# Gated cross-attention and MoE layer on eight cores: gate logits on VectorE, experts late in the down stage

### What does this kernel compute?

```python
h0 = layernorm(x)                                 # 256 x 1024, x after the attention half
logits = h0 @ gate_w                              # 256 x 8
routing_weights, _ = top_k(logits, 2)
h = relu(h0 @ up_w) ** 2                          # 256 x 2048
shared_out = h @ down_w                           # 256 x 1024
x_latent = h0 @ fc1_w                             # 256 x 512
expert_out = x_latent @ expert_w                  # 256 x 512
moe_out = expert_out * sum(routing_weights, axis=-1, keepdims=True)
routed_out = moe_out @ fc2_w                      # 256 x 1024
out = x + tanh(g_ffn) * layernorm(shared_out + routed_out, ln_gamma, ln_beta)
```

### What was edited?

The gate matmuls, the logit transposes and the broadcast by a matmul are gone. Instead eight DMAs of 512 KB put the whole gate matrix into every partition (gate_bc, 32 KB each). After the last up unit, ScalarE copies the normalised rows into four PSUM banks (steps xnP), and VectorE multiplies each bank with each expert's weights and adds up, 32 instructions in all, with the gate weights read at a step of eight floats. The routing sum then scales the two tiles of latent rows, which are kept in a tile of their own. The latent transposes stand ahead of down unit 15 and the four expert tiles behind it; fc2's four chunks come last in the down stage, bank by bank. The order of the weight units follows, two units more have places of their own in the freed memory of gate_bc, and the split of the expert tiles reads PSUM instead of SBUF.

```diff
@@ -55,12 +55,15 @@
 U_Q = U_KV + KC
 U_O = U_Q + OT
 U_FC1 = U_O + OT
-U_UP0 = U_FC1 + KC // FC1_KC
-U_EXP = U_UP0 + 2
-U_UP2 = U_EXP + LT // 2
-U_DOWN = U_UP2 + UT - 2
-UNITS = U_DOWN + DC
-UNIT_UP = [U_UP0, U_UP0 + 1] + [U_UP2 + j for j in range(UT - 2)]
+U_UP = U_FC1 + KC // FC1_KC
+U_DOWN = U_UP + UT
+LAT_AT = 15
+DOWN_A = 16
+U_EXP = U_DOWN + DOWN_A
+U_DOWN_B = U_EXP + LT // 2
+UNITS = U_DOWN_B + DC - DOWN_A
+UNIT_DOWN = [c + (U_DOWN if c < DOWN_A else U_DOWN_B - DOWN_A) for c in range(DC)]
+GATE_PARTS = 8
 STAGES = 4
 RING = 4
 HELD = {"o": 5, "down": 4}
@@ -118,10 +121,11 @@
     s += [("oL", 0, 0, last), ("oL", 0, 1, last), ("oL", 1, 0, last), ("oL", 1, 1, last[:2])]
     s += [("ln2T", 0, 0), ("ln2T", 0, 1), ("oL", 1, 1, last[2:])]
 
-    s += [("fc1", 0, 0), ("ln2T", 1, 0), ("ln2T", 1, 1), ("fc1", 0, 1), ("lat", 0), ("fc1", 1, 0), ("gate",)]
-    s += [("latT", 0), ("fc1", 1, 1), ("gateT",), ("lat", 1), ("up", 0), ("latT", 1), ("rbc",), ("up", 1)]
-    s += [("exp", j) for j in range(LT)] + [("up", j) for j in range(2, UT)]
-    s += [("down", c) for c in range(DC - HELD["down"])]
+    s += [("fc1", 0, 0), ("ln2T", 1, 0), ("ln2T", 1, 1), ("fc1", 0, 1), ("lat", 0), ("fc1", 1, 0), ("fc1", 1, 1), ("lat", 1)]
+    s += [("up", j) for j in range(UT)] + [("xnP", tt, h) for tt in range(TT) for h in range(2)]
+    s += [("down", c) for c in range(LAT_AT)] + [("latT", tt) for tt in range(TT)]
+    s += [("down", c) for c in range(LAT_AT, DOWN_A)] + [("exp", j) for j in range(LT)]
+    s += [("down", c) for c in range(DOWN_A, DC - HELD["down"])]
     s += [("downL", tt, h, held("down", DC)) for tt in range(TT) for h in range(2)]
     return s
 
@@ -195,7 +199,7 @@
         jobs += list(RIDERS.get(s, {}).values())
     lanes = {"kA": (0, 1, 2), "vA": (3, 4), "ln1T": (5, 6), "kB": (5, 6, 0), "vB": (7, 1),
              "q": (5, 6, 5, 6) + (5, 2) * (OT // 2), "max": (3, 4), "score": (0, 1), "pv": (6, 7, 6, 7, 6, 5, 7, 5), "oR": (2, 3, 4, 6),
-             "ln2T": (0, 1, 6, 7), "gate": (2,), "gateT": (3,), "fc1": (5, 4), "latT": (0, 1), "rbc": (2,), "exp": (3, 4, 5, 0),
+             "ln2T": (0, 1, 6, 7), "fc1": (5, 4), "xnP": (7, 0, 1, 6), "latT": (7, 0), "exp": (1, 6, 7, 0),
              "up": (6, 7, 1), "downR": (2, 3, 4, 5)}
     plan, fills, turn = {}, {}, {}
     for j in jobs:
@@ -241,10 +245,10 @@
 KEYS_FIRST = range(U_KV + 1, U_KV + 6)
 
 EARLY = [U_O + 4, U_O + 5]
-EXTRA = [U_O + 6, U_O + 9, UNITS - 1]
-EXTRA_FREE = {U_O + 6: ("score", SLOTS - 3, KT - 1), U_O + 9: ("score", SLOTS - 1, KT - 1), UNITS - 1: ("exp", LT - 1)}
-
-RING_UNITS = [u for u in range(U_Q, UNITS) if u not in EXTRA + EARLY and not U_FC1 <= u < U_UP0]
+EXTRA = [U_O + 6, U_O + 9, UNITS - 4, UNITS - 3]
+EXTRA_FREE = {U_O + 6: ("score", SLOTS - 3, KT - 1), U_O + 9: ("score", SLOTS - 1, KT - 1)}
+
+RING_UNITS = [u for u in range(U_Q, UNITS) if u not in EXTRA + EARLY and not U_FC1 <= u < U_UP]
 RING_AT = {u: n for n, u in enumerate(RING_UNITS)}
 
 
...
@@ -253,6 +257,9 @@
 
 O_SPLITS = {("score", 5, 1): [3], ("score", 5, 3): [4], ("score", 6, 1): [5], ("score", 6, 3): [6],
             ("o", 1): [7], ("o", 2): [8], ("o", 3): [9, 10], ("o", 4): [11]}
+
+
+EXTRA_AT = {("down", DC - HELD["down"] - 2): [UNITS - 4], ("down", DC - HELD["down"] - 1): [UNITS - 3]}
 
 
 def split_plan():
@@ -267,26 +274,22 @@
         if s in O_SPLITS:
             plan[s] += [U_O + c for c in O_SPLITS[s]]
         elif u is not None and s[0] != "o":
-            plan[s] += ahead(u)
-        if s == ("down", DC - HELD["down"] - 1):
-            plan[s] += EXTRA[2:]
+            plan[s] += sorted(EXTRA_AT.get(s, []) + ahead(u))
         if s[0] == "oL" and s[1:3] in FC1_SPLITS:
             plan[s] += FC1_SPLITS[s[1:3]]
         elif s[0] == "oL" and s[3][-1] < OT - 1:
-            plan[s] += [U_UP0]
+            plan[s] += [U_UP]
         elif s == ("fc1", 0, 1):
 
-            plan[s] += [U_UP0 + 1, U_EXP]
+            plan[s] += [U_UP + 1, U_UP + 2]
     return plan
 
 
 SPLITS = split_plan()
 assert [u for s in STEPS for u in SPLITS[s]] == list(range(U_Q + RING - 1, UNITS)), SPLITS
 
-COUNTED = [U_O + c for c in range(OT - 1)] + [U_DOWN + c for c in range(DC - 1)]
+COUNTED = [U_O + c for c in range(OT - 1)] + UNIT_DOWN[:DC - 1]
 LO_POOL = [u for u in range(UNITS) if u not in LO_DVE]
-SPLIT_TILES = [s for s in STEPS if s[0] in ("exp", "up")]
-T_ORDER = {s: n for n, s in enumerate(SPLIT_TILES)}
 
 
 def layer_kernel(nc, x, ctxT, g_x, g_f, w_kv, w_q, w_o, w_fc1, w_exp, w_up, w_down, w_gate, gamma, beta, out):
@@ -327,11 +330,12 @@
         q_lo = [place(f"q_lo{b}", [P, GROUP, SEQ], F32R, r_q + 8 * K * b + 4 * K) for b in range(2)]
         lat_hi = place("lat_hi", [P, LT, SEQ], F32R, r_q)
         lat_lo = place("lat_lo", [P, LT, SEQ], F32R, r_q + 4 * K)
-        extra_hi = [place(f"extra_hi{n}", [P, DIM], F32R, r_q + 8 * K * n) for n in range(2)]
-        extra_lo = [place(f"extra_lo{n}", [P, DIM], F32R, r_q + 8 * K * n + 4 * K) for n in range(2)]
+        extra_at = [r_q, r_q + 8 * K, r_big, r_big + 8 * K]
+        extra_hi = [place(f"extra_hi{n}", [P, DIM], F32R, at) for n, at in enumerate(extra_at)]
+        extra_lo = [place(f"extra_lo{n}", [P, DIM], F32R, at + 4 * K) for n, at in enumerate(extra_at)]
         kv_st = place("kv_st", [P, KC - STAGES, KVW], F32, r_q)
-        fc1_hi = place("fc1_hi", [P, U_UP0 - U_FC1, DIM], F32R, r_kv)
-        fc1_lo = place("fc1_lo", [P, U_UP0 - U_FC1, DIM], F32R, r_kv + 16 * K)
+        fc1_hi = place("fc1_hi", [P, U_UP - U_FC1, DIM], F32R, r_kv)
+        fc1_lo = place("fc1_lo", [P, U_UP - U_FC1, DIM], F32R, r_kv + 16 * K)
         moe_hi = place("moe_hi", [P, LT, SEQ], F32R, r_q + 8 * K)
         moe_lo = place("moe_lo", [P, LT, SEQ], F32R, r_q + 12 * K)
         kvw_hi = place("kvw_hi", [P, KC, KVW], F32R, r_big)
@@ -340,8 +344,9 @@
         p_lo = place("p_lo", [P, PRING, 2 * SEQ], F32R, r_big + 12 * K)
         o32 = place("o32", [P, OT, SEQ], F32, r_big + 24 * K)
         t32 = place("t32", [P, TRING, 2 * SEQ], F32, r_big + 36 * K)
-        r_diag = place("r_diag", [P, SEQ], F32, r_big + 44 * K)
-        r_bc = place("r_bc", [P, SEQ], F32, r_big + 45 * K)
+        gate_bc = place("gate_bc", [P, P, KC, EXPERTS], F32, r_big)
+        products = place("products", [P, 2, HALF], F32, r_big + 32 * K)
+        lat_rows = place("lat_rows", [P, TT, LAT], F32, r_big + 44 * K)
         c_st = place("c_st", [P, KC, SEQ], F32, r_o)
         c_hi = place("c_hi", [P, KC, SEQ], F32R, r_o + 8 * K)
         c_lo = place("c_lo", [P, KC, SEQ], F32R, r_o + 16 * K)
...
...
@@ -529,10 +531,17 @@
             load_unit(6)
             load_unit(7)
             load_x(1)
-            sp.dma_start(gate_st[:, :, :], w_gate).then_inc(gate_loaded, 16)
             for u in range(U_Q, UNITS):
                 load_unit(u)
-                if u == U_EXP:
+                if U_FC1 <= u < U_FC1 + GATE_PARTS:
+
+                    if u == U_FC1:
+                        when_full(sp, ("pv", SLOTS - 1))
+                        sp.wait_ge(o_ready, KV - 1)
+                    part = slice((u - U_FC1) * P // GATE_PARTS, (u - U_FC1 + 1) * P // GATE_PARTS)
+                    sp.dma_start(gate_bc[:, part].rearrange("q p k e -> q (p k e)"),
+                                 w_gate[part].rearrange("p k e -> (p k e)").partition_broadcast(P)).then_inc(gate_loaded, 16)
+                if u == U_UP + 2:
 
                     when_full(sp, ("oR", TT - 1, 1))
                     sp.dma_start(gam[:, :], gamma.partition_broadcast(P)).then_inc(gb_loaded, 16)
@@ -551,13 +560,16 @@
 
             def split_w(u):
                 n = unit_dram(u)[1]
-                if u in EXTRA:
+                if u in EXTRA[2:]:
+
+                    when_read(act, ("xnP", TT - 1, 1))
+                elif u in EXTRA:
 
                     when_full(act, EXTRA_FREE[u])
                 elif u in EARLY:
 
                     when_full(act, ("q", KV - 1, HT - 1))
-                elif U_FC1 <= u < U_UP0:
+                elif U_FC1 <= u < U_UP:
 
                     when_full(act, ("pv", SLOTS - 1))
                 elif u >= U_Q + RING:
@@ -710,28 +720,31 @@
                 elif kind == "lat":
 
                     b = when_full(act, ("fc1", s[1]))
-                    copy(xn[:, 0, s[1] * LAT:(s[1] + 1) * LAT], bank[b][:, 0:LAT]).then_inc(read[b], 1)
+                    copy(lat_rows[:, s[1], :], bank[b][:, 0:LAT]).then_inc(read[b], 1)
                 elif kind == "latT":
                     b = when_full(act, s)
                     copy(lat_hi[:, :, s[1] * P:(s[1] + 1) * P],
                          bank[b][:, :].rearrange("p (k s) -> p k s", k=LT)).then_inc(lat_hi_done, 1)
-                elif kind == "rbc":
+                elif kind == "up":
+                    b, _ = BANK[s]
+                    act.wait_ge(sum_done, s[1] + 1)
+                    nc.scalar.activation(bank[b][:, 0:SEQ], t32[:, s[1] % TRING, 0:SEQ],
```

(227 more changed lines are left out.)

13 lines of the change are left out of this document (removed).

### What does the profiler show before the change?

One profiled execution on the slowest core, in us unless ns is written; L12 is line 12 of the kernel. 1 busy time (PEld: TensorE's weight loads), 2 busy tenths in 40 slices (PEclk: granted clock), 3 DMA queues, 4 the chain that ended last, 5 costly groups with the idle time before them and its releaser, 6 DMA issues.

```text
span 300.0 us, 4235 instructions; the slowest of 8 cores (296.0 to 300.0 us)
## 1 busy us (share of the span) xinstructions
PE 287.8 (96%) x1561; PEld 246.2 (82%) x1561; DVE 159.7 (53%) x288; ACT 170.0 (57%) x283; POOL 206.7 (69%) x113
## 2 busy tenths in 40 slices
PE   7889999999999999999999999999999999999990
PEld 7778999988988988778888877898888888888780
DVE  4337339674584976876464633597666500000375
ACT  3536697457768878988651571546656544344200
POOL 0267065769787799983979323497899899998600
PEclk9999999999999999999999999999999999999997
DMA  6997015531240141352356284154756768686003
GB/s 149 281 286 264 9 51 160 172 134 45 72 141 9 63 140 40 109 188 89 93 187 168 50 271 143 26 184 140 211 151 200 203 190 228 222 205 206 12 20 120
DMA packets 13508, 42.24 MB, mean 141 GB/s; under 512 B 1840, under 2 KB 3120, under 8 KB 13488
## 3 DMA queue, kind: packets, MB, share of 16 engines
q1 hardware_dynamic: 13200, 41.98, 46.9%
q10 hardware_dynamic: 288, 0.00, 0.0%
HBM read 40.93 MB, written 1.05 MB: 140 GB/s over the span
## 4 chain that ended last, share of the span: by engine, by line
PE 78%; ACT 5%; DMA 4%; POOL 4%; DVE 4%; SPq 2%; issue 1%; DVEq 0%; ACTq 0%
PE bank L1108 15%; PE bank L1110 14%; PE bank L1109 14%; PE bank L1114 10%; PE bank L1115 5%; DMA kv_st<-in_w_kv 4%; PE bank L1147 2%; PE bank L1338 2%; PE bank L1352 2%; PE bank L1339 2%; PE bank L1340 2%; PE bank L1353 2%; PE bank L1354 2%; POOL p_lo L742 2%; POOL w_lo L742 2%; ACT w_hi L550 1%
## 5 line engine op out<-in xcount | busy, mean ns | idle before, releaser
L742 POOL TENSOR_TENSOR w_lo<-w_st,w_hi 128x1024 fp32r<-128x1024 f32 x57 | 138.0, 2438 | 46.4 <-ACT w_hi L550 46.4
L550 ACT ACTIVATE w_hi<-w_st 128x1024 fp32r<-128x1024 f32 x57 | 59.6, 1052 | 22.8 <-PE bank L1110 16.1
L1114 PE MATMUL bank<-x_parts,w_hi 128*128 128x512 f32 x128 | 45.8, 402 | 0.0
L1115 PE MATMUL bank<-x_parts,w_lo 128*128 128x256 f32 x128 | 35.9, 281 | 0.0
L742 POOL TENSOR_TENSOR p_lo<-t,p_hi 128x512 fp32r<-128x512 f32 x24 | 30.7, 1292 | 4.3 <-ACT p_hi L683 4.2
L1114 PEld LDWEIGHTS bank<-x_parts,w_hi 128*128 128x128 f32 x128 | 24.1, 188 | 6.1 <-POOL w_lo L742 0.3
L1108 PE MATMUL bank<-x_parts,w_hi 128*128 128x256 f32 x96 | 27.4, 286 | 0.2 <-DVE k_lo L865 0.2
L1109 PE MATMUL bank<-x_parts,w_hi 128*128 128x256 f32 x96 | 27.1, 282 | 0.0
L1110 PE MATMUL bank<-x_parts,w_lo 128*128 128x256 f32 x96 | 27.1, 282 | 0.0
L952 DVE TENSOR_REDUCE row_max<-bank 128x1 f32<-128x512 f32 x32 | 21.6, 690 | 8.6 <-PE bank L1147 8.1
L1115 PEld LDWEIGHTS bank<-x_parts,w_lo 128*128 128x128 f32 x128 | 24.2, 189 | 0.0
(11 more groups left out here) (196 smaller groups left out, 712.1 us busy)
## 6 DMA issues: line engine op xcount, KB each, us to landing
w_st<-in_w_down SPq DMA_DIRECT2D x20, 512.0 KB, 4.7
w_st<-in_w_up SPq DMA_DIRECT2D x16, 512.0 KB, 4.2
w_st<-in_w_q SPq DMA_DIRECT2D x12, 512.0 KB, 4.2
w_st<-in_w_o SPq DMA_DIRECT2D x12, 512.0 KB, 3.4
w_st<-in_w_fc SPq DMA_DIRECT2D x4, 512.0 KB, 4.0
kv_st<-in_w_kv SPq DMA_DIRECT2D x4, 384.0 KB, 13.7
w_st<-in_w_kv SPq DMA_DIRECT2D x3, 384.0 KB, 8.9
rows<-in_x SPq DMA_DIRECT2D x2, 512.0 KB, 14.6
```

The costliest lines, as they stand in the source:

```text
L550: copy = lambda o, i_: nc.scalar.activation(o, i_, ACT.Copy)
L742: return nc.gpsimd.tensor_tensor(out_, x32, hi.bitcast(F32), ALU.subtract)
L1114: mm(bank_.rearrange("p (a s) -> p a s", a=2), w, parts, start=first, stop=False)
L1115: return mm(bank_[:, 0:SEQ], wl, parts[:, 0, :], start=False, stop=final)
```

### How long did it take before?

| | before |
|---|---|
| time, median of 3 runs | 300.02 us (299.44 to 300.23) |
| span of the profiled execution | 300.0 us (cores 296.0 to 300.0) |
| PE busy | 287.8 us (96%) |
| PEld busy | 246.2 us (82%) |
| POOL busy | 206.7 us (69%) |
| ACT busy | 170.0 us (57%) |
| DVE busy | 159.7 us (53%) |
| DMA | 42.24 MB, mean 141 GB/s |

### What happened to the run time?

The kernel now needs 2.1% more time.

The changed kernel takes 305.84 us (median; 305.44 to 308.08), the kernel before beside it 299.73 us. The ratio is 1.0214, 95% interval 1.0188 to 1.0239: slower by 2.1%, about 6 us, where 2 us less had been forecast. Some executions of any of the kernels fall into a slower state, in which the cores of a die show a lower clock; the times of the kernels are medians of their other executions.

What follows compares the result with a forecast made beforehand. TensorE was taken to set the time, with the added work hidden. From 300.0 us, 2.5 us of gate work was subtracted and 0.5 us added for side effects: 298.0 us, range 296.9 to 302.0.

Steps and rivals of the forecast that it cites:

- 2.5 us of TensorE's gate work gained: On TensorE: gate matmuls 1.85 us, routing-sum broadcast 0.25 us, narrow logit transposes and a small gap about 0.4 us, removed.
- 0.5 us lost to side effects: Deducted for any wait on later-landing fc1 and first up weights and for splitting the last expert tiles.
- these weights land later: In the shared DMA queue: fc1 and first up weights land later because of the eight 0.5 MB broadcasts.
- little to no wait: At the fc1 and first up weights: expected from their later landing, within a 0.5 us deduction shared with another item.
- about 5 us: Ahead of the latent transposes: copies before the products plus routing sum after them, out of 40 us of down units.
- 1.1 us for each of 32 products: On VectorE, ahead of the latent transposes: longest each product may last before TensorE waits; 0.75 us each was expected.
- The rival with 305 us: On VectorE: step-of-eight gate weights run at half rate, 32 products last 42 to 48 us; chance one in five.
- the split of the last expert tiles: Just before the end: covered, together with any wait for later-landing weights, by the 0.5 us deduction.

### Why was the prediction wrong?

The forecast was 298.0 us: 2.5 us of TensorE's gate work gained, 0.5 us lost to side effects. It came out at 305.84 us.

**The main cause is where the eight gate broadcasts stand.** Put among the fc1 and first up weights they load the DMA engines fully from 158 to 176 us (share 1.00 and 0.98). The fc1 weights land in 8.7 us and not 4.0 us, ScalarE, which works in order, stands at weights that are not there, and the normalised and the transposed rows behind them come late. On the slowest core TensorE waits 3.5 us ahead of fc1, and its granted clock is 0.87 from 168 to 176 us and 0.91 in the 8 us after. With the broadcasts issued during the up and down stages, and nothing else changed, the kernel took 301.45 us, 4.4 us less; the same move gave 4.5 us (304.29 to 299.79 us) between two kernels in which the gate weights lie densely, so that a product reads them in runs of 128 adjacent floats. The prediction named this effect, "these weights land later", and allowed 0.5 us for it and the last expert tiles together. This is the step that failed: "little to no wait" stood there without a reason, neither a time at which the weights would land nor the engine that would wait for them was worked out, and the stretch had to carry fc1, up, gamma and beta within the same 25 us. How late the weights are differs by core (fc1 starts 42.1 to 46.3 us after the first output-projection matmul, before 42.1 to 42.2 us), and the time is that of the slowest one.

**The second cause is two chains at the start of the down stage, one hiding the other.** The prediction left "about 5 us" for the copies and the routing sum together and 1.1 us for each of 32 products. Here a second allowance failed. The four copies took 4.24 us of ScalarE, and they did not only delay VectorE: they held up the weight splits, so that TensorE waited 1.9 us for a down unit and on six of eight cores ran at half clock for some 3 us behind it, 1.6 us more. The routing sum took 8.1 us, 4.7 us of it in two small additions. The products took 34 us, a start every 1.07 us, just inside the allowance; with 3.7 us ahead of them and 8.1 us behind, 11.8 us where about 5 us had been allowed, the chain is 46 us from the last up matmul, where TensorE's work up to the latent transposes is 41 us long (40.9 us without any wait). The first of the two latent tiles is scaled some 1.5 us before the chain's end, which leaves about 3.5 us to wait. As TensorE had stood for the copies, only 0.8 us of this showed. Spreading the copies over four down units therefore gained nothing: 306.66 us against 305.84, with a wait of 3.5 us for the scaled latent rows, and matmuls at half clock behind it, in the place of the other one. Only with both out of the way, the copies spread and the gate weights dense, does it show what they cost. With the broadcasts moved in all of them, the kernel took 296.67 us, against 302.71 us with the step of eight floats, 299.79 us with the copies in a row and 301.45 us with both. So these two chains together cost 4.8 us, about as much as the broadcasts.

**The gain from TensorE was right in kind and forecast too small.** With the broadcasts moved, the copies spread and the gate weights dense, all three waits are gone and the kernel took 296.67 us, 3.4 us below before (ratio 0.9873, 0.9833 to 0.9914), against the 2.5 us of the sum. The stretch from the first fc1 matmul to the first up matmul fell from 14.7 to 12.1 us, 2.6 us, and from there to the last matmul it fell from 107.0 to about 106.4 us.

**The rival with 305 us hit the number by luck, not by its path.** It was that VectorE reads the gate weights at half rate because of their step of eight floats. It had products of 1.3 to 1.5 us and TensorE standing 7 us or more ahead of the latent transposes. A product took 1.07 us and the wait there was 0.8 us. Its premise does hold: the same products with the gate weights in runs of 128 floats took 0.61 us each, so the step of eight floats costs a factor of 1.75 (the other operands were described in four runs too, at the same addresses, and no run tries that alone). Of this the Trainium skill, page "Vector Engine (DVE) Microarchitecture Reference", section "Measured stream behaviour on trn2", under "The SBUF access granule: adjacent pairs", states that a port reads at full rate only where its consecutive elements come in runs of two or more adjacent words, and gives 1.73 against 1.05 ns per column for one source that hops 4 KiB at every element; the runs agree in kind, with 2.1 against 1.2 ns per column (1.07 and 0.61 us for 512 columns). But alone the dense layout was worth 1.5 us here (305.84 to 304.29 us, with overlapping intervals).

**What stayed as forecast:** the split of the last expert tiles caused no wait of TensorE in the changed kernel.

### What carries over to other kernels?

Extra transfers have to be priced in the stretch and the queue position where they are issued: look at what weights stand behind them, which in-order engine waits for these, and what that engine does next. When two chains end near the same point of the critical engine, the trace shows the later one alone, and taking it away may gain nothing until the other goes too; add up both chains from their common start before an edit. For a new elementwise stage, price its copies, its products in the layout they read, and its small tail separately.

### What did the runs show of the hardware?

- VectorE additions on 16 and on 2 columns, both operands in SBUF, lasted 2.35 and 2.39 us while GpSimd ran weight splits of 2.4 us almost end to end: the second began at 271.92 us, GpSimd's split at 271.90 us, and both ended within 0.02 us of each other. In the kernel before the same sum of two columns took 0.16 us with GpSimd idle. The scaling of the latent rows, two instructions on an SBUF tile of 512 columns each, took 0.9 to 5.1 us in different runs. The 32 products, which read one operand from PSUM, kept their pace beside the same GpSimd work. The Trainium skill, page "SBUF — State Buffer", section "SBUF: two separate sides", states that GpSimd and VectorE share a port pair under an exclusive lock, which a VectorE instruction with two SBUF inputs also wants against a GpSimd instruction that reads SBUF; the trace agrees with that, and no run here took GpSimd away to show it by itself.
- In the changed kernel a wait of 1.9 us was followed by about 3 us at half clock on six cores (44.6 us from the first down matmul to the latent transposes) and by none on two (43.0 us). In the kernel with the broadcasts moved, the gate weights dense and the copies in a row the same wait did it on three cores and not on five.
- With the broadcasts moved, the gate weights dense and the copies in a row, the addition of 16 columns lasted 12.8 us on two of the eight cores, beside eleven splits of GpSimd without a gap between them. There was room for it, and it cost TensorE no wait. Timeline of core 1, VectorE and then GpSimd:

```profile
248.86 12.77 DVE L905 TENSOR_TENSOR logits<-logit_parts 128x16 f32<-128x16 f32 x1
```

```profile
237.88 26.12 POOL L755 TENSOR_TENSOR w_lo<-w_st,w_hi 128x1024 fp32r<-128x1024 f32 x11
```
